# Side units of an attention kernel merged, and taken by VectorE one step later

### Which function is being tuned?

```
xn = layernorm(x, g_in)
q = (xn @ Wq).reshape(b, n, H, DH).transpose(0, 2, 1, 3) * DH ** -0.5
kv = xn @ Wkv
k, v = (kv[..., :DH], kv[..., DH:])          # null key and value put in front of both
sim = einsum('bhid,bjd->bhij', q, k) + bias  # bias: 16 x 2048 x 2048, shared by the batch
sim = where(causal_mask or mask, -max, sim)
out = einsum('bhij,bjd->bhid', softmax(sim), v)
out = out.transpose(0, 2, 1, 3).reshape(b, n, INNER)
return x + layernorm(out @ Wo, g_out)
```

### What was edited?

A query unit holds four heads (24 matmuls of 256 columns) in place of two; keys and values are one unit; an output unit is one batch at 512 columns (24 matmuls of 512) in place of half of one at 256. A full tile so has 13 side units in place of 22. The places of the units in the steps are worked out from a new table `TIME` in place of `COST`, and keys with values come behind the transposed attention outputs. On VectorE a unit is taken one step later: between the next step's bias additions and its `p_low`. In the prologue the scales of the null column and the moments of tile 1 are worked out right behind the last query unit.

```diff
--- before.py
+++ after.py
@@ -308,13 +308,13 @@
         assert piece == len(pieces)
 
 
-        BESIDE = [("q", i) for i in range(8)] + [
-            ("k", 0), ("att", 0), ("v", 0), ("att", 1), ("att", 2), ("att", 3), ("out", 0), ("out", 1), ("out", 2),
-            ("out", 3), ("x", 0), ("x", 1)]
-        COST = {"x": 4, "q": 12, "k": 12, "v": 24, "att": 4, "out": 24}
-        PROLOGUE = BESIDE[-2:] + [u for u in BESIDE if u[0] in "qkv"]
+        BESIDE = [("q", i) for i in range(H // 4)] + [
+            ("att", 0), ("att", 1), ("att", 2), ("att", 3), ("kv", 0), ("out", 0), ("out", 1), ("x", 0), ("x", 1)]
+        COST = {"x": 4, "q": 24, "kv": 36, "att": 4, "out": 24}
+        TIME = {"x": 8, "q": 24, "kv": 28, "att": 8, "out": 48}
+        PROLOGUE = BESIDE[-2:] + [u for u in BESIDE if u[0] in ("q", "kv")]
         EPILOGUE = [u for u in BESIDE if u[0] in ("att", "out")]
-        UQ = H // 2
+        UQ = H // 4
         assert (B, H, CO, D) == (2, 16, 8, 512)
 
         number = {(0, *u): n for n, u in enumerate(PROLOGUE)}
@@ -330,11 +330,11 @@
             theirs.sort(key=lambda e: BESIDE.index(e[1:]))
             start_at = first_step[STEPS * t + (0 if t + 1 < QT else 9)]
             end_at = first_step[STEPS * t + (STEPS - (3 if t < APART_FROM else 1) if t + 1 < QT else 23)]
-            total, before = sum(COST[e[1]] for e in theirs), 0
+            total, before = sum(TIME[e[1]] for e in theirs), 0
             for e in theirs:
                 cost = COST[e[1]]
                 at = start_at + before * (end_at - start_at) // total
-                before += cost
+                before += TIME[e[1]]
                 if t < APART_FROM:
                     beside[at].append((e, 0, cost))
                     continue
@@ -562,7 +562,7 @@
             def y_std(t, b=B - 1):
 
                 if t < QT - 1:
-                    eng.wait_ge(is_free(t, "out", 2 * b + 1), number[t, "out", 2 * b + 1] + 1)
+                    eng.wait_ge(is_free(t, "out", b), number[t, "out", b] + 1)
                 else:
                     eng.wait_ge(last_stats, b + 1)
                 inverse_std(yst if t < QT - 1 else yst[:, b:b + 1, :], sc[:, 8:9]).then_inc(ystd_ready, 1)
@@ -750,27 +750,29 @@
                         eng.wait_ge(is_free(t, "x", B - 1), number[t, "x", B - 1] + 1)
                     if t == 0 and i in (0, UQ // 2) and lo == 0:
                         eng.wait_ge(weights_ready, 1 + i // (UQ // 2))
-                    w = slice(i * P, (i + 1) * P)
-                    ins = products(dst[:, 0:B * P],
-                                   [(wqs[:, c, w], xs[:, c, :, :].rearrange("p b q -> p (b q)"))
-                                    for c in range(C) for wqs, xs in ((wqh, xth), (wqh, xtl), (wql, xth))], lo, hi)
-                elif kind == "k":
-                    if t == 0:
-                        eng.wait_ge(weights_ready, 3)
-                    ins = products(dst[:, 0:B * P],
-                                   [(ws[:, c, :, :].rearrange("p a d -> p (a d)"),
-                                     xs[:, c, :, :].rearrange("p b q -> p (b q)"))
-                                    for c in range(C) for ws, xs in ((wkh, xth), (wkh, xtl), (wkl, xth))], lo, hi)
-                elif kind == "v":
+                    each = 3 * C
+                    for k in range(2):
+                        if lo < each * (k + 1) and hi > each * k:
+                            w = slice((2 * i + k) * P, (2 * i + k + 1) * P)
+                            ins = products(dst[:, k * B * P:(k + 1) * B * P],
+                                           [(wqs[:, c, w], xs[:, c, :, :].rearrange("p b q -> p (b q)"))
+                                            for c in range(C) for wqs, xs in ((wqh, xth), (wqh, xtl), (wql, xth))],
+                                           lo - each * k, hi - each * k)
+                elif kind == "kv":
+                    each = 3 * C
                     if t == 0:
                         eng.wait_ge(weights_ready, 4)
-                    each = 3 * C
+                    if lo < each:
+                        ins = products(dst[:, 0:B * P],
+                                       [(ws[:, c, :, :].rearrange("p a d -> p (a d)"),
+                                         xs[:, c, :, :].rearrange("p b q -> p (b q)"))
+                                        for c in range(C) for ws, xs in ((wkh, xth), (wkh, xtl), (wkl, xth))], lo, hi)
                     for b in range(B):
-                        if lo < each * (b + 1) and hi > each * b:
-                            ins = products(dst[:, b * P:b * P + NSN],
+                        if lo < each * (b + 2) and hi > each * (b + 1):
+                            ins = products(dst[:, (B + b) * P:(B + b) * P + NSN],
                                            [(xs[:, c, b, :], ws[:, c, :])
                                             for c in range(C) for ws, xs in ((wvh, xth), (wvh, xtl), (wvl, xth))],
-                                           lo - each * b, hi - each * b)
+                                           lo - each * (b + 1), hi - each * (b + 1))
                 elif kind == "att":
                     if lo == 0:
                         eng.wait_ge(att_ready, TURNS * t + i + 1)
@@ -780,14 +782,12 @@
                                                   ident[:, :])
                 else:
 
-                    b, cols = i // 2, slice(i % 2 * D // 2, (i % 2 + 1) * D // 2)
                     if i == 0 and lo == 0:
                         eng.wait_ge(is_free(t, "att", TURNS - 1), number[t, "att", TURNS - 1] + 1)
-                        if t == 0 and i == 0:
+                        if t == 0:
                             eng.wait_ge(wo_ready, 4)
-                    ins = products(dst[:, 0:D // 2],
-                                   [(a[:, b, c, :], w[:, c, cols])
-                                    for c in range(CO) for a, w in ((ath, woh), (ath, wol), (atl, woh))], lo, hi)
+                    ins = products(dst, [(a[:, i, c, :], w[:, c, :])
+                                         for c in range(CO) for a, w in ((ath, woh), (ath, wol), (atl, woh))], lo, hi)
                 if hi == COST[kind]:
                     ins.then_inc(is_full(t, kind, i), 1)
 
@@ -856,7 +856,7 @@
                     eng.wait_ge(ones_ready, 1)
                 else:
                     eng.wait_ge(qb_in, 16 * (t + 1))
-                eng.wait_ge(is_free(t, "k", 0), number[t, "k", 0] + 1)
+                eng.wait_ge(is_free(t, "kv", 0), number[t, "kv", 0] + 1)
 
             eng.wait_ge(ident_ready, 1)
             for kind, i in PROLOGUE:
@@ -911,7 +911,7 @@
 
                 n = number[t, kind, i]
                 src = side_bank(t, kind, i)
-                if kind == "k":
+                if kind == "kv":
 
                     eng.wait_ge(is_high(t, "q", UQ - 1), number[t, "q", UQ - 1] + 1)
                     heads = slice(H // 2 if t == 0 else 0, H)
@@ -927,17 +927,18 @@
                 if kind == "x":
                     ins = high(xth[:, :, i, :], src.rearrange("p (c q) -> p c q", c=C))
                 elif kind == "q":
-                    for odd in range(2):
-                        ins = high(qa[0:DH, t % 2, 2 * i + odd, :, :],
-                                   src[DH * odd:DH * odd + DH, 0:B * P].rearrange("p (b q) -> p b q", b=B))
-                elif kind == "k":
-                    ins = high(k1[:, :, t * P:(t + 1) * P], src[:, 0:B * P].rearrange("p (b q) -> p b q", b=B))
-                elif kind == "v":
-                    ins = high(v[:, t, :, 0, :], src[:, 0:B * P].rearrange("p (b q) -> p b q", b=B)[:, :, 0:DH])
+                    for head in range(4):
+                        k = DH * (head % 2)
+                        ins = high(qa[0:DH, t % 2, 4 * i + head, :, :],
+                                   src[k:k + DH, head // 2 * B * P:(head // 2 + 1) * B * P].rearrange(
+                                       "p (b q) -> p b q", b=B))
+                elif kind == "kv":
+                    high(k1[:, :, t * P:(t + 1) * P], src[:, 0:B * P].rearrange("p (b q) -> p b q", b=B))
+                    ins = high(v[:, t, :, 0, :], src[:, B * P:2 * B * P].rearrange("p (b q) -> p b q", b=B)[:, :, 0:DH])
                 elif kind == "att":
                     ins = high(ath[:, :, 2 * i:2 * i + 2, :], src.rearrange("p (b c q) -> p b c q", b=B, c=2))
                 else:
-                    ins = high(y[:, i // 2, i % 2 * D // 2:(i % 2 + 1) * D // 2], src[:, 0:D // 2])
+                    ins = high(y[:, i, :], src)
                 ins.then_inc(is_high(t, kind, i), 1)
 
             def null_weights(t, it):
@@ -1002,7 +1003,7 @@
             for kind, i in PROLOGUE:
                 if (kind, i) == ("q", 0):
                     weights_high()
-                if kind == "v":
+                if kind == "kv":
                     nulls_high()
                 other(0, kind, i)
             for b in range(B):
```

(41 more changed lines are left out.)

### What does the profiler show before the change?

The page is one execution under the profiler, slowest core; times in us unless marked ns, Lnnn a source line. Parts: engine busy times, 40 slices in busy tenths (PEclk is TensorE's granted clock), DMA queues, the critical chain, the costliest instruction groups (busy, mean ns, idle before and its releaser), DMA issues.

```text
span 1925.5 us, 60082 instructions
## 1 busy us (share of the span) xinstructions
PE 1727.5 (90%) x22928; PEld 1367.8 (71%) x22928; DVE 1641.6 (85%) x4346; ACT 1396.7 (73%) x2893; POOL 881.1 (46%) x1261
## 2 busy tenths in 40 slices
PE   1689998898989998998998999999999998999997
PEld 1477776777778776776766767777777776776775
DVE  7787887888888978888888888898899888989986
ACT  2486776677777767777777777777778777778784
POOL 2164343232323216676565655564464444446444
PEclk9799999999999999999999999999999999999999
DMA  3132333232322318878768778776768566666662
GB/s 127 34 89 79 89 90 96 70 100 75 107 80 92 109 59 163 168 166 183 167 150 184 162 168 163 159 175 153 154 155 169 146 154 153 141 159 158 166 158 65
DMA packets 324830, 251.96 MB, mean 131 GB/s; under 512 B 276225, under 2 KB 282881, under 8 KB 321538
## 3 DMA queue, kind: packets, MB, share of 16 engines
q1 hardware_dynamic: 322464, 239.39, 51.8%
q10 hardware_dynamic: 2082, 8.73, 2.2%
HBM read 164.18 MB, written 8.39 MB: 90 GB/s over the span
## 4 chain that ended last, share of the span: by engine, by line
PE 60%; DVE 18%; issue 10%; ACT 9%; DMA 1%; POOL 1%; DVEq 0%; POOLq 0%; ACTq 0%
PE tp L727 16%; PE tp L820 12%; DVE ps L1294 8%; PE sp L808 7%; PE sp L810 6%; PE op L844 5%; PE op L848 4%; PE op L846 4%; ACT ps L958 4%; DVE ptl L1054 3%; DVE qa L1054 2%; PE tp L808 2%; ACT pth L908 2%; PE tp L810 2%; ACT qa L908 2%
## 5 line engine op out<-in xcount | busy, mean ns | idle before, releaser
L908 ACT ACTIVATE pth<-tp 128x512 f16<-128x512 f32 (+3 forms) x1024 | 519.6, 513 | 274.3 <-PE tp L820 248.3
L1054 DVE SCALAR_TENSOR_TENSOR ptl<-tp,pth 128x512 f16<-128x512 f32 (+3 forms) x1024 | 599.3, 586 | 5.8 <-ACT pth L908 5.1
L820 PE MATMUL tp<-ident,ps 128*128 128x128 f32 x3328 | 546.7, 277 | 25.5 <-ACT ps L958 19.9
L958 ACT ACTIVATE ps<-ps,lifted 128x1152 f32<-128x1152 f32 (+7 forms) x256 | 417.4, 1630 | 8.3
L820 PEld LDWEIGHTS tp<-ident,ps 128*128 128x128 f32 x3328 | 378.0, 141 | 43.5 <-DVE ptl L1054 22.7
L844 PE MATMUL op<-v,pth 128*128 128x64 f16 x3328 | 394.5, 193 | 5.6 <-DVE ptl L1054 5.2
L844 PEld LDWEIGHTS op<-v,pth 128*128 128x128 f16 x3328 | 307.4, 98 | 129.5 <-DVE ptl L1054 65.0
L808 PE MATMUL sp<-k,qa 128*128 128x512 f16 (+3 forms) x985 | 348.5, 354 | 53.1 <-DVE rowmin L1294 51.2
L848 PE MATMUL op<-v,ptl 128*128 128x64 f16 x3328 | 391.6, 193 | 0.0
L846 PE MATMUL op<-v,pth 128*128 128x64 f16 x3328 | 390.9, 192 | 0.0
L652 POOL CAST hl<-ps 128x512 f16<-128x512 f32 x256 | 156.5, 611 | 492.3 <-ACT ps L958 492.0
(11 more groups left out here) (142 smaller groups left out, 3507.6 us busy)
## 6 DMA issues: line engine op xcount, KB each, us to landing
bs<-in_fside_16xSxS SPq DMA_DIRECT2D x16, 1024.0 KB, 5.3
bs<-in_fside_16xSxS SPq DMA_DIRECT2D x16, 960.0 KB, 5.2
bs<-in_fside_16xSxS SPq DMA_DIRECT2D x16, 896.0 KB, 5.1
bs<-in_fside_16xSxS SPq DMA_DIRECT2D x16, 832.0 KB, 5.8
bs<-in_fside_16xSxS SPq DMA_DIRECT2D x16, 768.0 KB, 5.0
bs<-in_fside_16xSxS SPq DMA_DIRECT2D x16, 704.0 KB, 5.0
bs<-in_fside_16xSxS SPq DMA_DIRECT2D x16, 640.0 KB, 4.7
bs<-in_fside_16xSxS SPq DMA_DIRECT2D x16, 576.0 KB, 4.5
```

What stands on the lines that cost most here:

```text
L820: ins = nc.tensor.transpose(unit_bank(n)[:, i * P:(i + 1) * P], ps[:, row % ROWS, kb * P:(kb + 1) * P], ident[:, :])
L908: return nc.scalar.activation(dst, src, ACT.Copy, scale=scale)
L958: nc.scalar.activation(ps[:, row % ROWS, 0:(t + 1) * P], ps[:, row % ROWS, 0:(t + 1) * P], ACT.Exp, bias=most, scale=-1.0, accum_out=rsum[ ...
L1054: return nc.vector.scalar_tensor_tensor(out=dst, in0=src, scalar=scale, in1=hi_half, op0=ALU.mult, op1=ALU.subtract)
```

### How fast was the old version?

| | |
|---|---|
| time, median of 3 runs | 1933.34 us (1931.27 to 1933.92) |
| profiled execution | 1927.51 us, its span 1925.5 us |
| TensorE matmuls | 1727.5 us busy (90%) |
| VectorE | 1641.6 us busy (85%) |
| ScalarE | 1396.7 us busy (73%) |
| GpSimd | 881.1 us busy (46%) |
| chain that ended last | PE 60%, DVE 18%, issue 10%, ACT 9% |
| granted TensorE clock, mean | 0.99 |
| TensorE busy in 110 to 450, 450 to 850, 850 to 1900 us | 306.1 of 340, 365.7 of 400, 994.8 of 1050 us |
| statistics of an output unit, 256 wide | 60 on VectorE, 432 ns each |
| copy of an output unit, 256 wide | 60 on ScalarE, 379 ns each |
| the same two operations at 512 wide, other tensors | 674 ns (VectorE), 593 ns (ScalarE) |
| spacing of starts of matmuls, 256 and 512 wide | 0.11 and 0.22 us |

### Did it help?

New time over old: 1.0091, so slower.

The changed kernel takes 1950.12 us (1941.99 to 1953.28, 5 runs) against 1931.27 us for the kernel before: 1.0091 times as long, 95% interval 1.0069 to 1.0112. It is slower by 0.9%, where 1.3% faster was forecast. The profiled execution took 1941.99 us and is the fastest of the five; its span is 1939.9 us.

The account below looks back on a forecast made before the run. TensorE was taken as nearly full behind the prologue, VectorE close behind, so only TensorE's idle time could be won. The terms -28 - 6 + 6 + 2 = -26 us gave 1907 us, range 1880 to 1937 us.

Parts of the forecast that it names:

- bursts in the first tiles: Up to tile 3 a unit is one burst; doubled output units take 5.3 us, queries 2.6 us: 6 us charged.
- the prologue 2 us: Before the tiles, the scales of the null column overlap with less work: 2 us charged.
- the merging itself gives little: Side units: matmuls stream at either width, TensorE's work stays; VectorE saves 0.4 us a tile, ScalarE 0.3 us.
- The strongest way to the other side: Four high and low halves at once and doubled bursts outrun the lookahead, `p_low` late: 1950 us; slower had chance 0.17.
- The gain from the later place: Additions ahead of VectorE's unit win back two thirds of TensorE's 43 us wait from 850 us: 28 us.
- its rival: The forecast's opposing case: `p_low` comes late and TensorE waits more than it gains, 1950 us; slower had chance 0.17.
- a gain of 6 us: From 450 to 850 us, TensorE gets back some 6 us by the same pattern of additions ahead of the unit.

### Why was the prediction wrong?

The prediction was that taking the units later on VectorE would win back 34 us of TensorE's waits for bias additions, that merging would change nearly nothing, and that bursts in the first tiles would cost 6 us and the prologue 2 us: 1907 us in all. The kernel took 1950.12 us.

**Main cause of the outcome.** Merging the query units from two heads to four costs 73 us: with query units of two heads and all else of the change kept but the new place of the null-column scales in the prologue, the kernel took 1877.06 us (0.9724 of the time before, 0.9705 to 0.9743). So the rest of the change was worth 54 us, and the queries turned it into a loss of 19 us. Between the two profiled executions the difference is 64.1 us: 39.6 us in tiles 8 to 15, 10.7 us in tile 0, 8.8 us in tiles 1 to 3, the rest in the start and in tiles 4 to 7.

**The step that failed: "the merging itself gives little".** It was priced by busy time, and busy time is indeed unchanged (VectorE 1641.6 us before, 1640.9 us after). What changed is the length of one uninterrupted turn. ScalarE now copies four heads in 1.54 us and VectorE works 1.73 us on their low halves, and VectorE can't start before ScalarE has ended, since the unit reports once. In the trace of the changed kernel VectorE is away from the main work for 1.49 us of waiting and 1.73 us of work, and the low half of the turned exponentials, which TensorE needs, comes 3.2 us late; TensorE idles 2.40 us. With units of two heads VectorE waited 4.4 us in all for queries in the same part of the program, from 825 to 1840 us, with four heads 30.2 us from 850 to 1900 us; TensorE's waits for `ptl` were 21.1 us, none over 0.8 us, against 32.4 us with waits up to 2.5 us. When the same copies were left out of both kinds of unit, so that a merged unit again had two, the gap in tiles 8 to 15 fell from 39.6 to 3 us, with TensorE's 24 matmuls for each merged unit unchanged (1872.25 and 1846.67 us in all). That is the evidence that the length of the copies, and not of the matmuls, costs in the late tiles. Two reservations stand: leaving out work also leaves slack that a merged unit can use, and the attempt to keep all copies and spread them over steps gained nothing (1946.48 us), because TensorE then waited 24.5 us for the queries' bank in place of 6.8 us.

**The same wait costs a second time through the clock.** Behind the 2.40 us of idle time the granted clock was 0.51 for some 3 us, 1.2 in place of 2.4 GHz, and matmuls of 256 columns came 0.21 us apart in place of 0.11. Tiles 8 to 15 of the changed kernel, and then of the one with small query units, by windows:

```profile
744.47:1939.92 1195.45, 1117.90 (x15168) 842.02 (x15163) 1045.09 (x2737) 906.20 (x1665) 663.00 (x871) 0.99 0.69 159
```

```profile
719.95:1875.84 1155.89, 1108.15 (x15168) 837.07 (x15163) 1045.58 (x2737) 905.41 (x1665) 662.19 (x871) 1.00 0.72 164
```

The matmuls are the same 15168. Of the 39.6 us between these stretches, 29.8 us are idle time of TensorE and 9.8 us longer busy time. Over the whole execution the mean granted clock was 0.982 in the changed kernel and 0.991 with small query units. What the clock withheld is 0.018 x 1939.9 = 35 us against 0.009 x 1875.8 = 17 us, so its part is an estimate of at most 18 of the 64 us; TensorE's busy time for its 22208 matmuls differs by 1730.9 - 1714.7 = 16 us. Busy time isn't a clean measure of the clock: with small query units and VectorE's old place it was 1733.9 us at a mean clock of 0.989. No run here separates the clock's part from the waits that come before it. The Trainium skill, in "TensorE: Matmul & The Clock Gate", section "HAM oscillation — how this bites in real kernels", describes a kernel whose waits for transfers throttle the array again and again, and takes the penalty as half of the throttled time. The trace agrees in the one place shown, where the clock fell within an idle stretch.

**The strongest way to the other side was this one.** The prediction named it, four high and four low halves in one go on each engine and a late `p_low`, at 1950 us, but gave a slower kernel only 0.17. It was not one risk among others: the turns of 1.6 us each were readable from rows (4 x 379 ns on ScalarE, 4 x 423 ns on VectorE), and the same profile showed a pair of 0.86 us with a wait of 1.61 us before it already stopping TensorE for 1.14 us. Doubling both should have been a term of the sum.

**The gain from the later place: the mechanism was right, its reach was not.** From 850 us on TensorE's waits for bias additions fell from 43.4 to 7.9 us, more than the two thirds forecast. With nothing but the later place added to the kernel before (1924.62 us in all), tiles 8 to 15 became faster by 30.7 us, close to the 28 us forecast. That closeness is in part luck: from 850 us on the same kernel waited 17.5 us for `ptl` in place of 1.2 us, a cost that the forecast had only in its rival. But a gain of 6 us was forecast for 450 to 850 us, and alone the later place made tiles 4 to 7 slower by 25.1 us: up to tile 7 the scores of a step are issued only within it, behind the side unit, so VectorE waited for them (91.8 us from 110 to 850 us, against 23.1 us before). That reading comes from the program and these waits; no run moved the scores. Alone it is worth 0.34%, all in all. Beside merged units it is worth more: 36 us where outputs and keys with values were merged and the query units small (1913.53 to 1877.06 us), 64 us where the query units were merged too (2013.70 us with VectorE's old place, 1950.12 us with the new one). That it covers part of the wait for ScalarE fits the 119.0 us that VectorE waited for queries at the old place.

**The bursts in the first tiles** were charged 6 us; tile 0 alone lost 11.8 us. It has no output units, only the doubled query units and the merged keys and values, and with small query units it took 46.6 us in place of 57.3 us, so it is the queries. In its trace VectorE waits for scores behind the 24 matmuls of a unit, most of which started 0.21 us apart:

```profile
88.05 0.42 PE L727 MATMUL tp<-xth,wqh 128*128 128x256 f16 x1
88.27 0.42 PE L727 MATMUL tp<-xtl,wqh 128*128 128x256 f16 x1
...
91.89 0.35 DVE L1292 CUSTOM_DVE_ANT_0 ps<-sp,bs,nsn 128x128 f32<-128x128 f32 x1 [2.97 <-PE sp L810]
```

The unit's matmuls started from 86.93 to 91.10 us, so the burst took 4.3 us, where the forecast had 2.6 us for it at 0.11 us apart. Over tile 0 the granted clock was 0.77, against 0.86 in the kernel before, and TensorE was busy 39.3 us in place of 31.7 us: 7.6 of the 11.8 us are longer busy time. How much is the burst of matmuls, how much the four copies, is open: in tile 0 every run kept both or neither. The start is 4.2 us later where 2 us were forecast; it stayed 3.0 us later with query units of two heads and the null-column scales back behind the fifth unit, and was 5.0 us later when only the query units of the kernel before were merged, so it isn't that step alone. Which part of the prologue it is wasn't tried.

**The merged keys and values, the wide outputs and the new places** together made the kernel 0.83% faster at VectorE's old place (1913.53 us, ratio 0.9917, 0.9902 to 0.9932). The forecast had 0.7 us a tile of saved work for the outputs and called it off the path. Which of the three parts earns the 17 us was not taken apart.

### What carries over to other kernels?

A side unit that passes through several engines in their program order should be priced by the longest turn that it takes on an engine beside the main work, and by the wait for the engine ahead of it, not by its busy time. Merging is worth a try where the number of operations falls (two copies of 256 columns into one of 512; here such merges with the new places gained 17 us); where the operations stay as many and only stand together, keep the units small, or the lookahead of the main pipeline must cover the whole turn. Moving a unit behind other work helps only if that work's inputs are ready by then: look in which step its producer issues them.

### What did the hardware show that was not expected?

One idle stretch of 2.4 us was followed by about 3 us at a granted clock of 0.51, in a part of the execution that stood at 0.99 in the mean. It is no rule: the longest idle stretch of tiles 8 to 15 in the same trace, 2.53 us, came and went at 1.00, as this window and the one behind it show.

```profile
771.40:774.00 2.60, 0.08 (x2) 0.00 (x0) 2.04 (x6) 2.53 (x6) 2.52 (x4) 1.00 0.22 43
774.00:781.00 7.00, 6.99 (x96) 5.57 (x97) 5.86 (x19) 3.22 (x8) 5.43 (x9) 1.00 1.02 165
```

The kernel whose TensorE was idle longest, the kernel before with merged query units (262 of 2038.2 us), had the lowest mean granted clock, 0.958, and was the slowest. Copies spread over several steps don't stay apart if the engine has nothing else between them: ScalarE ran them together, 1.53 us, in some of the units.
